# Embedding rows of seven small tables picked by TensorE for the second batch block as well as the first

### Which function is being tuned?

```python
e = jnp.stack([tbl_f[ids[:, f]] for f in range(26)], axis=1)      # 512 x 26 x 32
x1 = einsum('bik,bjk,hij->bhk', e, e, W1) + b1[None, :, None]     # h = 128
x2 = einsum('bik,bjk,hij->bhk', x1, e, W2) + b2[None, :, None]
z = concatenate([x1, x2], axis=1).sum(-1)                         # 512 x 256
h = maximum(concatenate([z, dense_ctx], axis=1) @ W_top1 + b_top1, 0)
h = maximum(h @ W_top2 + b_top2, 0)
y = h @ W_top3
```

### What was edited?

Seven tables of block 1 (the ones of at most 1,024 rows) are no longer gathered: TensorE picks their rows too, in two further groups of 28 matmuls together, before the 19th product of `F`. The places for the comparison do not come by matmul as in block 0: a host-made list of the 7 x 128 indices is sent to all partitions by one transfer of 448 KB, into the tail of `F` that is written last, and VectorE compares its low bytes with the row number (`heat_next`). The choices for block 1 stand after `join_own(1)`. The first load of the indices takes 37 columns, not 26. The spreads of block 0 are regrouped: fields 11 to 15, 0 to 6, 16 to 21, 7 to 10, 22 to 25, in place of 11 to 14, 15 to 16, 0 to 6, 7 to 10, 17 to 25; the second moves behind the 12th copy of `F`, the third and fourth behind the 18th. The sum of `wz` moves behind the products of fields 0 to 6.

```diff
...
@@ -34,11 +35,13 @@
 SPAN = FOLDS * P
 KINDS = [(7, 4), (4, 5)]
 N_PICK = sum(n for n, _ in KINDS)
+N_NEXT = KINDS[0][0]
+N_PICKS = [N_PICK, N_NEXT]
 OPTIONS = max(options for _, options in KINDS)
 PER_BANK = [4, 2]
-def dlrm_tower(nc, ids, tables, small_in, w2_in, w1_in, wz_in, top_in, topd_in, dense_in, out):
+def dlrm_tower(nc, ids, next_in, tables, small_in, w2_in, w1_in, wz_in, top_in, topd_in, dense_in, out):
     K = tables[0].shape[1]
     BATCH = out.shape[0]
     BLOCKS = BATCH // P
@@ -88,7 +91,7 @@
     DIRECT = range(24, NF)
-    PARTS = [[(N_PICK, 15), (15, 17), (0, 7), (7, N_PICK), (17, NF)]]
+    PARTS = [[(N_PICK, 16), (0, 7), (16, 22), (7, N_PICK), (22, NF)]]
     PARTS += [[(0, HALF), (HALF, 20), (20, 24)]] * (BLOCKS - 1)
     LAG = 6
@@ -100,7 +103,7 @@
         return sum(len(parts) for parts in PARTS[0:b])
-    ORDER = [[*range(N_PICK, 18), *range(0, 7), *range(18, 22), *range(7, N_PICK), *range(22, NF)]]
+    ORDER = [[*range(N_PICK, 17), *range(0, 7), *range(17, 22), *range(7, N_PICK), *range(22, NF)]]
     ORDER += [list(range(NF))] * (BLOCKS - 1)
     def turned_by(b, f0, f1):
@@ -110,11 +113,15 @@
     PICKED = []
     for kind, (n, options) in enumerate(KINDS):
         at = sum(m for m, _ in KINDS[0:kind])
-        PICKED += [(kind, at + i, min(PER_BANK[kind], n - i)) for i in range(0, n, PER_BANK[kind])]
+        PICKED += [(0, kind, at + i, min(PER_BANK[kind], n - i)) for i in range(0, n, PER_BANK[kind])]
+    PICKED += [(1, 0, i, min(PER_BANK[0], N_NEXT - i)) for i in range(0, N_NEXT, PER_BANK[0])]
     CASTS = [range(n, min(n + 4, N_PICK)) for n in range(0, N_PICK, 4)]
+    def picked(b, f):
+        return b < len(N_PICKS) and f < N_PICKS[b]
+
     def gathers(b, f):
-        return len([n for n in range(b % 2, b + 1, 2) if n > 0 or f >= N_PICK])
+        return len([n for n in range(b % 2, b + 1, 2) if not picked(n, f)])
     with ExitStack() as ctx:
         def sb(name, shape, dt=F32):
@@ -131,9 +138,9 @@
         row_of_f = sb("row_of_f", [P, FOLDS])
         place = sb("place", [P, N_PICK], I32)
         place_f = sb("place_f", [P, N_PICK])
-        option = sb("option", [P, N_PICK], I32)
-        mask = sb("mask", [P, N_PICK, OPTIONS])
-        hot = sb("hot", [P, N_PICK, FOLDS, P])
+        option = sb("option", [P, len(N_PICKS), N_PICK], I32)
+        mask = sb("mask", [P, len(N_PICKS), N_PICK, OPTIONS])
+        hot = sb("hot", [P, sum(N_PICKS), FOLDS, P])
         kept = [sb(f"kept{kind}", [P, n, options, K]) for kind, (n, options) in enumerate(KINDS)]
         emb = [sb(f"emb{n}", [P, NF, K]) for n in range(2)]
         embT = [sb(f"embT{n}", [P, ROWS, NF]) for n in range(2)]
@@ -146,6 +153,11 @@
         w1_nat = sb("w1_nat", [P, 2, FW])
         w1f = sb("w1f", [P, FW])
         F = sb("F", [P, NF, FW])
+
+
+        N_CLEAR = NF - -(-N_NEXT * P // FW)
+        sent = F[:, N_CLEAR:NF, :].rearrange("p c w -> p (c w)")[:, 0:N_NEXT * P].bitcast(I32)
+        next_places = sent.bitcast(U8).rearrange("p (f n b) -> p f n b", n=P, b=4)[:, :, :, 0]
         same = F[:, :, 0:SAME].rearrange("p c (r s) -> p c r s", s=HALF + 1)
         mixed = F[:, :, SAME:FW - 1].rearrange("p c (b a) -> p c b a", a=HALF)
         wz_nat = sb("wz_nat", [P, 2, N_Z1 * P])
...
@@ -278,19 +292,20 @@
         @block.sync
         def _(sp):
-            sp.dma_start(idx[:, 0, :], ids[:, 0:NF]).then_inc(s_ids0, 16)
+            all_idx, soon = idx[:, :, :].rearrange("p b f -> p (b f)"), NF + N_PICK
+            sp.dma_start(all_idx[:, 0:soon], ids[:, 0:soon]).then_inc(s_ids0, 16)
             sp.wait_ge(s_ids0, 16)
             sp.dma_start(w1_nat[:, :, :], w1_in).then_inc(s_w1, 16)
             load_w2(sp, 0)
             sp.dma_start(small[0][:, :, :, :].rearrange("p f h r -> p (f h r)"), small_in[0]).then_inc(s_small[0], 16)
             load_w2(sp, 1)
+            sp.dma_start(sent[:, :], next_in[0:1, :].to_broadcast([P, N_NEXT * P])).then_inc(s_sent, 16)
             load_w2(sp, 2)
             sp.dma_start(small[1][:, :, :, :].rearrange("p f h r -> p (f h r)"), small_in[1]).then_inc(s_small[1], 16)
             sp.dma_start(wz_nat[:, :, :], wz_in).then_inc(s_wz, 16)
             for n in range(3, len(W2_CHUNKS)):
                 load_w2(sp, n)
-            sp.dma_start(idx[:, 1:BLOCKS, :], ids[:, NF:BLOCKS * NF].rearrange("p (b f) -> p b f", f=NF)
-                         ).then_inc(s_ids, 16)
+            sp.dma_start(all_idx[:, soon:], ids[:, soon:]).then_inc(s_ids, 16)
             sp.dma_start(denseT[:, :], dense_in).then_inc(s_dense, 16)
             sp.dma_start(topd[:, :], topd_in).then_inc(s_dense, 16)
             sp.dma_start(top[:, :], top_in).then_inc(s_top, 16)
@@ -318,8 +333,8 @@
             nc.gpsimd.iota(row_of[:, :], pattern=[[P, FOLDS]], base=0, channel_multiplier=1).then_inc(s_row_of, 1)
             pool.wait_ge(s_ids0, 16)
             for b in range(BLOCKS):
-                for f in range(N_PICK if b == 0 else 0, NF):
-                    if b == 1 and f == 0:
+                for f in range(N_PICKS[b] if b < len(N_PICKS) else 0, NF):
+                    if b == 1 and f == N_NEXT:
                         pool.wait_ge(s_ids, 16)
                     if b >= 2 and f == 0:
                         pool.wait_ge(s_turned, NF * (b - 1))
@@ -350,13 +365,15 @@
             for c in range(NF):
                 act.wait_ge(s_F_ps, c + 1)
+                if c == N_CLEAR:
+                    act.wait_ge(s_hot_next, 1)
                 nc.scalar.copy(F[:, c, :], ring[c % RING][:, 0:FW]).then_inc(s_F, 1)
                 if c == 5:
                     spread(0, 0)
+                if c == 11:
                     spread(0, 1)
-                if c == 11:
+                if c == 17:
                     spread(0, 2)
-                if c == 22:
                     spread(0, 3)
             spread(0, 4)
             nc.scalar.copy(pairs[1][:, :, ALONE:ALONE + HALF], embT[0][:, :, 0:HALF]).then_inc(s_alone, 1)
...
@@ -474,7 +491,7 @@
                 nc.vector.tensor_copy(row_of_f[:, :], row_of[:, :]).then_inc(s_row_of_f, 1)
                 dve.wait_ge(s_option, 1)
                 for o in range(OPTIONS):
-                    last = nc.vector.tensor_scalar(mask[:, :, o], option[:, :], float(o), None, ALU.is_equal)
+                    last = nc.vector.tensor_scalar(mask[:, :, :, o], option[:, :, :], float(o), None, ALU.is_equal)
                 last.then_inc(s_mask, 1)
             def heat(n):
@@ -488,21 +505,28 @@
                                                    None, ALU.is_equal)
                 last.then_inc(s_hot, 1)
+            def heat_next():
+                dve.wait_ge(s_sent, 16)
+                for h in range(FOLDS):
+                    last = nc.vector.tensor_scalar(hot[:, N_PICK:N_PICK + N_NEXT, h, :], next_places,
+                                                   row_of_f[:, h:h + 1], None, ALU.is_equal)
+                last.then_inc(s_hot_next, 1)
+
             def choose(n):
-                kind, f, m = PICKED[n]
+                b, kind, f, m = PICKED[n]
                 options = KINDS[kind][1]
-                i = f - PICKED[[k for k, _, _ in PICKED].index(kind)][1]
+                i = f - sum(m for m, _ in KINDS[0:kind])
                 dve.wait_ge(s_mask, 1)
                 dve.wait_ge(s_picked, n + 1)
-                rows = picked_ps[n][:, 0:m * options * K].rearrange("p (f o k) -> p f o k", o=options, k=K)
-                nc.vector.tensor_tensor(kept[kind][:, i:i + m, :, :], rows, mask[:, f:f + m, 0:options].unsqueeze(3)
+                rows = picked_ps[n % len(picked_ps)][:, 0:m * options * K].rearrange("p (f o k) -> p f o k", o=options, k=K)
+                nc.vector.tensor_tensor(kept[kind][:, i:i + m, :, :], rows, mask[:, b, f:f + m, 0:options].unsqueeze(3)
                                         .to_broadcast([P, m, options, K]), ALU.mult).then_inc(s_kept, 1)
                 dve.wait_ge(s_kept, n + 1)
                 at = kept[kind][:, i:i + m, :, :]
                 nc.vector.tensor_tensor(at[:, :, 0:2, :], at[:, :, 0:2, :], at[:, :, 2:4, :], ALU.add).then_inc(s_half, 1)
                 dve.wait_ge(s_half, n + 1)
-                rows = emb[0][:, f:f + m, :]
+                rows = emb[b][:, f:f + m, :]
                 last = nc.vector.tensor_tensor(rows, at[:, :, 0, :], at[:, :, 1, :], ALU.add)
                 if options == 5:
                     last.then_inc(s_four, 1)
@@ -511,8 +535,8 @@
                 last.then_inc(s_chosen, 1)
             def turn(b, f):
-                if b == 0 and f < N_PICK:
-                    dve.wait_ge(s_chosen, 1 + [f in range(f0, f0 + m) for _, f0, m in PICKED].index(True))
+                if picked(b, f):
+                    dve.wait_ge(s_chosen, 1 + [b == n and f in range(f0, f0 + m) for n, _, f0, m in PICKED].index(True))
                 else:
                     dve.wait_ge(s_emb[b % 2][f], 16 * gathers(b, f))
```

(40 more changed lines are left out.)

### Where does the old version spend its time?

The page is one execution under the profiler, slowest core; times in us unless marked ns, Lnnn a source line. Parts: engine busy times, 40 slices in busy tenths (PEclk is TensorE's granted clock), DMA queues, the critical chain, the costliest instruction groups (busy, mean ns, idle before and its releaser), DMA issues.

```text
span 154.2 us, 3226 instructions
## 1 busy us (share of the span) xinstructions
PE 138.3 (90%) x1134; PEld 126.8 (82%) x1134; DVE 105.0 (68%) x542; ACT 99.6 (65%) x210; POOL 92.5 (60%) x100
## 2 busy tenths in 40 slices
PE   0999999609999899999999999999995799999994
PEld 0979676309998789989899998999994799899992
DVE  7584899999999859990799975249994470408000
ACT  8547878996569978286669468666634476660022
POOL 4777877777777777777777777777777600000000
PEclk9999999965999999999999999999999789999999
DMA  1999920101121111101100100011011100000000
GB/s 13 357 393 395 272 87 13 17 11 21 14 46 30 34 17 17 11 11 13 19 15 11 18 13 13 13 17 13 15 17 13 13 4 0 4 0 0 0 4 0
DMA packets 5564, 7.59 MB, mean 49 GB/s; under 512 B 2152, under 2 KB 4048, under 8 KB 5420
## 3 DMA queue, kind: packets, MB, share of 16 engines
q1 hardware_dynamic: 2572, 5.86, 11.3%
q0 software_dynamic: 2976, 1.53, 7.2%
HBM read 7.12 MB, written 0.00 MB: 46 GB/s over the span
## 4 chain that ended last, share of the span: by engine, by line
POOL 53%; PE 20%; issue 17%; DMA 6%; ACT 2%; POOLq 1%; DVE 0%
POOL emb L328 53%; PE ring L766 8%; PE z_ps L784 5%; DMA emb<-in_tbl,idx 4%; PE h_ps L833 3%; PE z_ps L842 3%; ACT diag L348 2%; DMA idx<-in_ids 1%; POOLq L119 1%; PE z_ps L850 1%; PE z_ps L807 0%; PE h_ps L824 0%; DVE embT L518 0%; ACT h L404 0%; ACT z L393 0%
## 5 line engine op out<-in xcount | busy, mean ns | idle before, releaser
L328 POOL DMA_INDIRECT emb<-in_tbl,idx x93 | 91.8, 987 | 29.4 <-issue 27.7
L766 PE MATMUL ring<-diag,pairs 128*96 128x108 f32 (+1 forms) x512 | 52.2, 265 | 5.4 <-ACT diag L348 5.4
L766 PEld LDWEIGHTS ring<-diag,pairs 128*96 128x96 f32 (+1 forms) x512 | 51.0, 175 | 7.1 <-issue 6.0
L372 ACT COPY room_t<-ring 96x432 f32<-96x432 f32 (+1 forms) x64 | 32.7, 517 | 16.1 <-PE ring L766 16.1
L348 ACT COPY diag<-embT 32x128 f32<-32x128 f32 (+4 forms) x56 | 33.6, 600 | 8.7 <-DVE embT L518 8.1
L532 DVE TENSOR_TENSOR pairs<-embT 128x192 f32<-128x192 f32 (+12 forms) x104 | 35.6, 381 | 4.9 <-PE ring L766 4.3
L784 PE MATMUL z_ps<-room_t,w 124*128 124x128 f32 (+7 forms) x256 | 30.7, 277 | 0.9 <-ACT w L418 0.7
L518 DVE STREAM_TRANSPOSE embT<-emb 128x32 f32<-128x32 f32 x104 | 18.8, 222 | 17.7 <-DMA emb<-in_tbl,idx 17.4
L784 PEld LDWEIGHTS z_ps<-room_t,w 124*128 124x128 f32 (+7 forms) x256 | 29.3, 191 | 1.8 <-ACT w L418 0.9
L756 PE MATMUL ring<-w1f,room_t 128*128 128x352 f32 x52 | 16.1, 461 | 0.0
L353 ACT COPY F<-ring 128x352 f32<-128x352 f32 x26 | 11.1, 455 | 5.3 <-PE ring L756 3.2
(11 more groups left out here) (71 smaller groups left out, 112.6 us busy)
## 6 DMA issues: line engine op xcount, KB each, us to landing
room_t<-in_w SPq DMA_DIRECT2D x6, 256.0 KB, 7.6
emb<-in_tbl,idx POOLq DMA_INDIRECT x93, 2.4
top<-in_top SPq DMA_DIRECT2D x1, 1026.5 KB, 11.6
w<-in_small SPq DMA_DIRECT2D x1, 896.0 KB, 6.1
w<-in_small SPq DMA_DIRECT2D x1, 640.0 KB, 7.6
wz_nat<-in_wz SPq DMA_DIRECT2D x1, 640.0 KB, 9.1
w_nat<-in_w SPq DMA_DIRECT2D x1, 352.0 KB, 3.1
room_t<-in_w SPq DMA_DIRECT2D x1, 128.0 KB, 10.3
```

The costliest lines, as they stand in the source:

```text
L328: nc.gpsimd.indirect_dma_start(emb[b % 2][:, f, :], None, tables[f], bass.IndirectOffsetOnAxis(ap=idx[:, b, f:f + 1], axis=0)).then_inc(s_ ...
L372: nc.scalar.copy(dst, src).then_inc(s_T, 1)
L766: last = nc.tensor.matmul(ring[n % RING][0:ROWS_OF[c], i * WIDE:(i + 1) * WIDE], pairs[c][:, r, :], diag[:, r, :, :], start=True, stop=True)
```

### How long did it take before?

| what | value |
|---|---|
| time, median of 3 runs (lowest to highest) | 156.27 us (155.72 to 157.49) |
| the profiled execution: time, span | 156.01 us, 154.2 us |
| TensorE matmuls busy | 138.3 us, 90% of the span |
| VectorE busy | 105.0 us, 68% |
| ScalarE busy | 99.6 us, 65% |
| GpSimd busy | 92.5 us, 60% |
| chain that ended last | GpSimd 53%, TensorE 20%, issue 17%, DMA 6% |
| bytes moved in slices 2 to 5 of 40 (3.85 us each) | 357, 393, 395, 272 GB/s |
| VectorE, first two choices of block 0 (128x512 and 128x384) | 17.05 to 19.67 us |
| VectorE, end of the folding of the second chunk | 52.1 us |
| TensorE, start of the transposes that want it | 55.69 us |
| ScalarE, waits between 9 and 34 us | 0.47 us before the spread at 14.97, 1.01 us before that at 20.42 |

### What did the forecast say?

The prediction took TensorE to bound blocks 1 and 2 and GpSimd's gathers to set the end only at block 3: 156.27 - 4.95 + 0.6 = 151.9 us, range 150.6 to 153.8.

### What happened to the run time?

The kernel now needs 3.0% less time.

The changed kernel takes 151.86 us (median of 4 runs, 151.12 to 151.99) against 156.88 us for the kernel before in the same comparison (155.72 to 158.21). The ratio is 0.9697, with a 95% interval from 0.963 to 0.9764. The ratio compares executions in the chip's usual state alone, and so leaves out the one of 158.21 us, which ran in its slower one. The profiled execution took 151.12 us with a span of 149.2 us, the shortest of the runs; the spans of the others are 149.9 to 150.1 us.

What follows compares the result with a forecast made beforehand.

Steps and rivals of the forecast that it cites:

- the gathers bound only the last block: Between the sums of blocks 2 and 3: only there gathers set the end; block 3 follows 4.95 us sooner.
- the spread with `z` behind it: ScalarE stood 4.29 us before a spread of block 3, waiting for a gather, with block 2's z queued behind.
- the rest of the lead of 9.1 us: Later gathers go 9.1 us earlier; the other 4 us buy nothing, as TensorE is then the limit throughout.
- block 0 costs about 0.6 us: First spread may slip, so block 0 starts about 0.3 to 1.2 us later; 0.6 taken.
- VectorE's comparison: In block 0, two new comparisons of 896 columns cost at most 2.6 us, set among waits for gathers.
- The broadcast: Transfer of 448 KB before block 0's first spread: near 1.2 us at the rate of the table.
- regrouping leaves ScalarE's work about equal: Block 0's spreads: regrouping leaves ScalarE's work about equal; ScalarE sets when the sums of block 0 start.
- the picks as free: In block 0, the 28 new matmuls cost 3.3 us, but come while ScalarE spreads and copies.
- the new choices of block 1 fit into VectorE's slack: Two new choices, 2.6 us, delay folding the second chunk, which has some 3 us of room before TensorE wants it.

### Why was the prediction right?

The main cause of the gain of 3% is that seven gathers less take GpSimd out of the path at one place, the last block, whose sums begin 4.99 us earlier (120.56 us, not 125.55). It is shown by putting the seven gathers back, into a tile that nothing reads, with all the rest of the change in place: the time went from 151.86 back to 156.83 us, a ratio of 0.9997 to the kernel before.

**That the gathers bound only the last block, by 4.95 us.** This was the main term, read off as the distance between the sums of block 2 and 3 (31.36 us) less that between blocks 1 and 2 (26.41 us). It measured 31.36 - 26.23 = 5.13 us. The method was better than adding up waits: ScalarE's wait was 4.29 us, and TensorE's stall behind it only 2.98 us. From the first matmul of layer 1 to the sums of block 3 passed 8.55 us before and 4.29 us after, 4.26 us less; 1.28 us of that are not the stall but slower matmuls behind it. These are the stretches of the kernel before, from the end of the stall to the sums of block 3:

```profile
120.59:123.10 2.51, 2.51 (x13) 2.51 (x14) 1.17 (x6) 0.38 (x1) 1.78 (x2) 0.60 0.10 13
123.10:125.55 2.45, 2.45 (x18) 2.35 (x16) 2.32 (x12) 2.30 (x6) 0.00 (x0) 0.72 0.06 7
```

The granted clock is 0.60 and then 0.72 after TensorE stood for 2.98 us; in the changed kernel it is 1.00 in the whole stage, with no such stall. The Trainium skill, "TensorE: Matmul & The Clock Gate", in "What's actually happening", says that the clock has just two levels, 1.2 and 2.4 GHz, which the chip picks by how busy TensorE has been; means of 0.60 and 0.72 are then mixtures of the two. The trace agrees: the granted clock is 0.50 from 122.90 to 123.90 us and 1.00 from 124.90 to 125.55.

The slower matmuls are still not why block 3 began late. The prediction named one way in which the gathers hold TensorE up, the spread with `z` behind it. It missed a second: before the sums of a block TensorE also waits until VectorE has transposed the last two fields straight into `diag`, and so for the very last gather. In the kernel before, VectorE's part of it was this:

```profile
124.53 0.91 DVE L524 STREAM_TRANSPOSE diag<-emb 32x32 f32<-32x32 f32 x4
```

It ended at 125.44 us, and the sums began at 125.55. With the seven gathers put back it ended at 125.79 us and the sums began at 125.89; there `z` had held TensorE for only 1.76 us, the granted clock stayed at 1.00, and TensorE then stood 2.95 us for the last field. With the regrouping alone the times are 126.08 and 126.18 us. So in all three kernels with 93 gathers the sums of block 3 begin 0.10 or 0.11 us behind the last field, and 3.7 to 3.8 us after the last gather is issued. At the full clock the kernel before would most likely have waited there too.

The last 0.87 us of the 5.13 lie in block 2: its layer 1 began 22.81 us after its sums before the change, and 21.94 us after. In the trace of the kernel before VectorE waits 0.95, 0.52 and 1.44 us for gathers between 99 and 103.4 us, before it copies the sums of block 2, and TensorE then waits for those copies at 111.76 and at 114.00 us. With the seven gathers put back and with the regrouping alone it is 21.94 us, and neither was faster than the kernel before: where the last gather decides, such waits ahead of it cost nothing more.

**That the rest of the lead of 9.1 us buys nothing.** Right, and shown: with three of the seven gathers still issued the kernel took 152.06 us. Had each gather been worth its share, it would have been 154.0 us. With the three, VectorE finished the last field at 120.02 us and the sums of block 3 began at 121.35 us, after an idle time of only 0.31 us; with none it finished it at 118.10 us, and they began at 120.56 us.

**That block 0 costs about 0.6 us.** In the profiled execution its sums started 0.92 us later, inside the forecast 0.3 to 1.2 us, and 0.62 us came back at once. TensorE stood 2.47 us before them and not 4.81, and the first 128 matmuls ran at a granted clock of 0.88 and not 0.84, in 13.92 us and not 14.55. The four kernels of the experiments bear this out: three with a stall of 2.47 or 2.48 us took 13.87 to 13.92 us, the one with 4.88 us took 14.53. The prediction did not see this return. VectorE's comparison was well sized: it took 2.20 us (at most 2.6 was forecast). The broadcast was not: it was put at near 1.2 us and took 7.1 us from issue to landing, and VectorE stood 1.12 us for it. In the two kernels with gathers put back, which have the same block 0, it took 8.8 and 8.6 us, VectorE stood 1.61 and 1.43 us, and the sums of block 0 began at 36.29 and 36.14 us, 1.84 and 1.69 us later than in the kernel before (those of block 1, 1.21 and 1.07 us later). The profile of the changed kernel is of its fastest run, 151.12 us against a median of 151.86, so its 0.92 us may well be less than the usual price. That forecast and median agree within 0.1 us (151.9 and 151.86) is luck; single runs lie from 151.12 to 151.99 us.

**That regrouping leaves ScalarE's work about equal.** True of the work, and yet this is the step in which the reasoning was thin: it treated the regrouping as neutral and the picks as free. The picks are nearly free only with the regrouping. With the picks kept and the old groups and order put back, the kernel took 155.98 us, 4.1 us more: ScalarE stood 3.27 us while TensorE picked, and TensorE stood 4.88 us afterwards for the last spread. (In the profiles some 0.8 to 0.9 us of the difference goes with a later broadcast and not with the old groups, since the two kernels with gathers put back are late by that too.) Regrouping alone, without picks, gave 156.77 us, a ratio of 0.9995: nothing, as long as the last block waits for its gathers. The forecast for the changed kernel came out right since both parts were made together; anyone who had used the same reasoning for the picks alone would have been 4 us off.

**That the new choices of block 1 fit into VectorE's slack.** The folding of the second chunk ended at 54.2 us, 2.1 us later than before (2.6 was forecast), and TensorE began the transposes that want it at 55.98 us, against 55.69 before, behind its own work and with no wait.

### What carries over to other kernels?

Where an engine is a queue that feeds equal blocks, compare the distances between the blocks: the one that is longer than the others shows where the queue binds, and the difference is what can be won. What the queue fixes there is a moment and not the distance: with block 0 begun 2.39 us later by the regrouping alone, the last distance shrank from 31.36 to 30.43 us and the time stayed. So look also for the last thing that the queue delivers, and for when the other engine asks for it; the longest single wait (4.29 us here) need not be the one that decides. Work taken off the queue beyond that point was worth nothing here, and it can be tested by putting some of it back with nobody reading it. Once the queue no longer binds, a delay in the prologue counts again (3.67 us of it, and 4.1 us of time, with the old groups), so work that is added there has to stand where the other engine is busy with something that doesn't need it.

### What did the runs show of the hardware?

Matmuls put into a stall of TensorE can shorten what comes behind them. With the regrouped spreads and no picks TensorE stood for 2.65 us; then 8 matmuls took 4.16 us at a granted clock of 0.63, or 0.52 us each. With 28 picks in that place (3.29 us) the clock stayed at 1.00 and 16 such matmuls took 4.90 us, 0.31 us each. From the start of the third set of `F` products to the sums of block 0 passed 15.36 us without the picks (21.48 to 36.84), and 14.04, 14.04 and 14.05 us in the three kernels with picks and new groups, 1.3 us less for more work. These kernels differ from the one without picks also in the comparison and the broadcast, both of which lie before that stretch.

Most gathers hold GpSimd for 0.95 us and the next follows 0.30 us later, in the first block as in the last. From its issue to its landing one takes 2.4 us (median); of the 14 issued in the first 20 us, while the loads of the weights run, the median is 5.6 us, and the pace of issue is the same. The Trainium skill, "DMA: Bandwidth & Descriptors", in "Anatomy of one DMA", gives a nearly constant cost of about 2.0 us for one such transfer, most of it the confirmation that the data landed. The trace agrees on the size, with 2.4 us, outside the first 20 us; what part the confirmation has no run here shows. What a queue of gathers costs goes by the distance between two of them, though, since landings overlap.

A transfer of 448 KB that sends one row of 3.5 KB to all 128 partitions took 7.1 us from issue to landing, behind four loads of 1,760 KB together in the same queue; in the two kernels with gathers put back it took 8.8 and 8.6 us. The 896 KB load two places ahead of it took 5.9, 7.5 and 7.1 us in the same three profiles. An estimate from the rate of the bytes alone (1.2 us) says little about when a transfer lands that stands behind others.
